# Graph network with routed experts: rank matmuls, row buffers, the store's queue and one message in four

## The edit

In the message stage ScalarE makes the fourth tile of messages of each group, as four scaled copies (one for each head), and VectorE the other three; four semaphores of the score become one. In the dispatch stage the normalized rows have three buffers in place of two, each with its own semaphore; VectorE forms the running sums of the picks before the rank matmuls instead of after the slots; and the ranks of a group come from two matmuls over all its columns. In the expert stage the stores of the tiles are issued by ScalarE, one tile later in its order, in place of SyncE. The combine stage's ring has four buffers in place of six.

```diff
@@ message stage: gather
-                    gather(e, rows, gat_d, s4_msg, G)
+                    gather(e, rows, gat_d, s4_msg, G - 1, s4_last)
@@ message stage: scalar
                     def body(i, q, first, last):
...
                             weigh(i, q)
+                        e.wait_ge(s4_exp, i + 1)
+                        arrived(e, 1, i, q)
+                        for h in range(NHEAD):
+                            ins = s.activation(msg[q % 2][:, G - 1, h * FH:(h + 1) * FH], rows[q][:, G - 1, h * FH:(h + 1) * FH], ACT.Copy,
+                                               scale=msg[q % 2][:, G - 1, D + h:D + h + 1])
+                        ins.then_inc(s4_last, 1)
                         if not last:
                             weigh(i + 1, (q + 1) % DEEP)
                         if not over(i, AHEAD):
                             flip(i + AHEAD, (q + AHEAD) % DEEP)
@@ message stage: tensor
-                            e.wait_ge(s4_msg, i * G + j + 1)
+                            if j < G - 1:
+                                e.wait_ge(s4_msg, i * (G - 1) + j + 1)
+                            else:
+                                e.wait_ge(s4_last, i + 1)
@@ message stage: vector
-                        for j in range(G):
+                        for j in range(G - 1):
                             v.tensor_tensor(hm[:, j, :, :], hr[:, j, :, :],
...
@@ dispatch
+            HELD = 3
...
-                xn4 = [sb(f"xn4_{q}", [P, G, D], ctx=stA) for q in range(2)]
+                xn4 = [sb(f"xn4_{q}", [P, G, D], ctx=stA) for q in range(HELD)]
...
@@ dispatch: tensor
-                            for r in range(nb):
-                                o = bR[:, r * NE:(r + 1) * NE]
-                                m(o, earlier[:, :], both[:, r, :], start=True, stop=False)
-                                for r2 in range(r):
-                                    m(o, ones[:, :], both[:, r2, :], start=False, stop=False)
-                                ins = m(o, ones[:, :], before[:, :], start=False, stop=True)
-                            ins.then_inc(d_rank, 1)
...
+                            o = bR[:, 0:nb * NE]
+                            m(o, earlier[:, :], both[:, 0:nb, :].rearrange("p r x -> p (r x)"), start=True, stop=False)
+                            m(o, ones[:, :], before[:, 0:nb, :].rearrange("p r x -> p (r x)"), start=False, stop=True).then_inc(d_rank, 1)
@@ dispatch: vector
                         def scale(i):
-                            if i >= 2:
-                                e.wait_ge(d_sent, 16 * 2 * G * (i - 1))
+                            if i >= HELD:
+                                e.wait_ge(d_sent[i % HELD], 16 * 2 * G * (i // HELD))
...
-                            v.tensor_tensor(both[:, 0:nb, :], pick[0][:, 0:nb, :], pick[1][:, 0:nb, :], ALU.add).then_inc(d_both, 1)
+                            do(v.tensor_tensor(both[:, 0:nb, :], pick[0][:, 0:nb, :], pick[1][:, 0:nb, :], ALU.add))
+                            if i:
+                                do(v.tensor_copy(before[:, 0, :], before[:, G, :]))
+                            for r in range(nb):
+                                do(v.tensor_tensor(before[:, r + 1, :], before[:, r, :], both[:, r, :], ALU.add))
+                            v.memset(lone[:, :], 0.0).then_inc(d_both, 1)
                             e.wait_ge(d_rank, i + 1)
...
-                            for r in range(nb):
-                                do(v.tensor_tensor(before[:, :], before[:, :], both[:, r, :], ALU.add))
@@ expert tiles: sync
                             if not last:
                                 load(t + 2, q, True)
-                            e.wait_ge(f_yb, t + 1)
-                            e.dma_start(y_d[bass.ds(t * P, P), :], yb[q][:, :]).then_inc(f_out[q], 16)
@@ expert tiles: scalar
+                        def store(t, q):
+                            e.wait_ge(f_yb, t + 1)
+                            e.dma_start(y_d[bass.ds(t * P, P), :], yb[q][:, :]).then_inc(f_out[q], 16)
...
                             if not (last and q == 1):
                                 gelu(t + 1, 1 - q, first)
+                            if not (first and q == 0):
+                                store(t - 1, 1 - q)
@@ combine
-                RING = 6
+                RING = 4
```

More of the change, by code:

```diff
@@ L446, in lo, with gather @@
             return SE[:, bass.ds(i * G + j, 1), 0].bitcast(F32)
-        def gather(e, slot, table, free, each=1):
+        def gather(e, slot, table, free, each=1, last=None):
             for i in range(NG):
@@ L452, in gather @@
                     e.wait_ge(free, (i - DEEP + 1) * each)
+                    if last is not None:
+                        e.wait_ge(last, i - DEEP + 1)
                 for j in range(G):
@@ L569, in build @@
             s4_look = sem("s4_look")
-            s4_z = [sem(f"s4_z{k}") for k in range(4)]
+            s4_z = sem("s4_z")
             s4_exp = sem("s4_exp")
             s4_msg = sem("s4_msg")
+            s4_last = sem("s4_last")
             s4_sum = sem("s4_sum")
@@ L591, in weigh @@
                     def weigh(i, q):
-                        e.wait_ge(s4_z[3], i + 1)
+                        e.wait_ge(s4_z, i * 4 + 4)
                         s.activation(msg[q % 2][:, :, D:MW], z[q % 2][:, :, :], ACT.Exp).then_inc(s4_exp, 1)
@@ L621, in look @@
                         if not early(i, 2):
-                            e.wait_ge(s4_z[2], i - 1)
+                            e.wait_ge(s4_z, i * 4 - 5)
                         for j in range(G):
@@ L664, in score @@
                         e.wait_ge(s4_look, i + 1)
[L665 to L671, removed]
+                        v.tensor_tensor(z[p][:, :, :], look[:, :, 0:NHEAD], rows[q][:, :, D:MW], ALU.add).then_inc(s4_z, 1)
+                        e.wait_ge(s4_z, i * 4 + 1)
+                        v.scalar_tensor_tensor(z[p][:, :, :], z[p][:, :, :], 0.2, z[p][:, :, :], ALU.mult, ALU.max).then_inc(s4_z, 1)
+                        e.wait_ge(s4_z, i * 4 + 2)
+                        v.tensor_tensor(z[p][:, :, :], z[p][:, :, :], look[:, :, NHEAD:2 * NHEAD], ALU.subtract).then_inc(s4_z, 1)
+                        e.wait_ge(s4_z, i * 4 + 3)
+                        v.tensor_scalar(z[p][:, :, :], z[p][:, :, :], 0.0, None, ALU.min).then_inc(s4_z, 1)
                     for i in range(AHEAD):
@@ L1455, in build @@
                 both = sb("both", [P, G, NE], ctx=stA)
-                before = sb("before", [P, NE], ctx=stA)
+                before = sb("before", [P, G + 1, NE], ctx=stA)
                 place = sb("place", [P, G, NE], ctx=stA)
@@ L1468, in build @@
                 none = sb("none", [P, NE], ctx=stA)
+                lone = sb("lone", [P, 1], ctx=stA)
                 past = sb("past", [1, NTILE, NE], ctx=stA)
@@ L1480, in build @@
                 d_slots = sem("d_slots")
-                d_sent = sem("d_sent")
+                d_sent = [sem(f"d_sent{q}") for q in range(HELD)]
+                d_cleared = sem("d_cleared")
                 d_cnt = sem("d_cnt")
@@ L1502, in _ @@
                                     g.indirect_dma_start(out=disp_d, out_offset=bass.IndirectOffsetOnAxis(ap=slots[:, i * G + r, k:k + 1], axis=0),
-                                                         in_=xn4[i % 2][:, r, :], in_offset=None).then_inc(d_sent, 16)
+                                                         in_=xn4[i % HELD][:, r, :], in_offset=None).then_inc(d_sent[i % HELD], 16)
                         e.wait_ge(d_zero, 1)
@@ L1506, in _ @@
                             g.indirect_dma_start(out=disp_d, out_offset=bass.IndirectOffsetOnAxis(ap=zero_slots[:, x_:x_ + 1], axis=0),
-                                                 in_=zero_rows[:, :], in_offset=None).then_inc(d_sent, 16)
-                        e.wait_ge(d_sent, 16 * (2 * NB + NE))
+                                                 in_=zero_rows[:, :], in_offset=None).then_inc(d_cleared, 16)
+                        for q in range(HELD):
+                            e.wait_ge(d_sent[q], 16 * 2 * sum(sizes[q::HELD]))
+                        e.wait_ge(d_cleared, 16 * NE)
                     @block.scalar
@@ L1522, in turn @@
                                 for r in range(sizes[i]):
-                                    ins = nc.tensor.transpose(bH[k][:, r * P:(r + 1) * P], xn4[i % 2][:, r, k * P:(k + 1) * P], ident[:, :])
+                                    ins = nc.tensor.transpose(bH[k][:, r * P:(r + 1) * P], xn4[i % HELD][:, r, k * P:(k + 1) * P], ident[:, :])
                             ins.then_inc(d_T, 1)
@@ L1537, in _ @@
                             e.wait_ge(d_both, i + 1)
-                            for r in range(nb):
-                                o = bR[:, r * NE:(r + 1) * NE]
-                                m(o, earlier[:, :], both[:, r, :], start=True, stop=False)
-                                for r2 in range(r):
```

(30 more changed lines are left out.)

## What the kernel has to compute

```python
# block 1: graph attention, 4 heads of 64
h = (x @ W).reshape(N, 4, 64)
e = leaky_relu(al[row] + ar[col], 0.2)         # one score per edge and head
m = segment_max(e, row)
ex = exp(e - m[row])
msg = (ex / denom[row])[:, :, None] * h[col]   # one message per edge
x = x + segment_sum(msg, row)
...
# block 4: 8 experts, two for each row
top_vals, top_idx = top_k(xn @ Wr + br, 2)
w = softmax(top_vals)
for e in range(8):
    y_e = gelu(xn @ W1[e] + b1[e]) @ W2[e] + b2[e]
    y = y + y_e * w_full[..., e, None]
x = x + y
```

## Where the time went without the edit

| what | value |
|---|---|
| median of 3 runs | 18820.1 us (18819.75 to 18822.29) |
| profiled execution, its own time | 18815.59 us |
| its span in the profile | 18813.8 us |
| TensorE busy, share of the span | 66% |
| VectorE busy | 58% |
| ScalarE busy | 37% |
| GpSimd busy | 18% |
| message stage, first to last gather issue | 2499.6 to 3647.0 us |
| dispatch stage, first to last scatter of rows | 17674.0 to 17932.8 us |
| expert stage, first to last load issue | 17956.2 to 18667.5 us |
| combine stage, first to last gather issue | 18682.8 to 18804.6 us |

### Its profile

One profiled execution on the slowest core, in us unless ns is written; L12 is line 12 of the kernel. 1 busy time (PEld: TensorE's weight loads), 2 busy tenths in 40 slices (PEclk: granted clock), 3 DMA queues, 4 the chain that ended last, 5 costly groups with the idle time before them and its releaser, 6 DMA issues. The chain is left out here.

```text
span 18813.8 us, 642778 instructions
## 1 busy us (share of the span) xinstructions
PE 12406.2 (66%) x240096; PEld 9726.6 (52%) x240097; DVE 10863.1 (58%) x66689; ACT 6927.9 (37%) x36689; POOL 3444.7 (18%) x3746
## 2 busy tenths in 40 slices
PE   0208988667777777777777777777777777355564
PEld 0103345456666666666666666666666666133432
DVE  7307878755555555555555555555555555644422
ACT  0009931144444444444444444444444444100011
POOL 1777766500000000000000000000000000077201
PEclk9999988755555555555555555555555555677698
DMA  0000023300000000000000000000000000033212
GB/s 21 16 2 5 2 68 95 73 7 3 3 3 3 3 3 3 3 3 3 3 3 3 3 3 3 3 3 3 3 3 3 3 3 3 15 105 105 67 41 69
DMA packets 217640, 361.70 MB, mean 19 GB/s; under 512 B 94508, under 2 KB 151808, under 8 KB 214018
## 3 DMA queue, kind: packets, MB, share of 16 engines
q0 software_dynamic: 141456, 251.78, 5.3%
q1 hardware_dynamic: 73330, 71.27, 1.2%
HBM read 272.13 MB, written 50.67 MB: 17 GB/s over the span
## 5 line engine op out<-in xcount | busy, mean ns | idle before, releaser
L887 PE MATMUL bank<-h_parts,w_lo 128*128 128x1 f16 x100000 | 4541.3, 167 | 1668.0 <-DVE h_parts L1003 1668.0
L991 DVE TENSOR_REDUCE gate_in<-bank 128x2 f32<-128x10 f32 x25000 | 3388.6, 166 | 2719.4 <-PE bank L893 2719.4
L887 PEld LDWEIGHTS bank<-h_parts,w_lo 128*128 128x128 f16 x100000 | 3641.5, 105 | 2222.2 <-DVE h_parts L1003 2191.0
L893 PE MATMUL bank<-h_parts,w_hi 128*128 128x2 f16 x100000 | 4207.7, 166 | 0.0
L893 PEld LDWEIGHTS bank<-h_parts,w_hi 128*128 128x128 f16 x100000 | 3632.1, 104 | 0.0
L819 ACT ACTIVATE sig_f<-gate_in 128x2 f32<-128x2 f32 x6250 | 1268.8, 203 | 6095.5 <-DVE gate_in L991 6095.5
L901 PE MATMUL bank<-xp,ident_b 128*128 128x6 bf16 x25000 | 1741.7, 179 | 1652.2 <-DVE gate_in L991 1469.5
L901 PEld LDWEIGHTS bank<-xp,ident_b 128*128 128x128 bf16 x25000 | 1241.8, 109 | 2340.6 <-DVE gate_in L991 2143.4
L867 POOL COPY B<-h_rows 128x256 f32 (+1 forms) x49 | 19.4, 396 | 12091.3 <-DVE h_rows L1004 12091.3
L1003 DVE TENSOR_TENSOR h_parts<-sig_o,tan_c 128x2 f16<-128x2 f32 x6250 | 1028.6, 165 | 1681.1 <-ACT tan_c L827 1681.1
L825 ACT ACTIVATE sig_o<-gate_in 128x2 f32<-128x2 f32 x6250 | 1270.4, 203 | 574.9 <-DVE gate_in L991 3.9
(11 more groups left out here) (312 smaller groups left out, 14306.9 us busy)
## 6 DMA issues: line engine op xcount, KB each, us to landing
xe<-dispatched SPq DMA_DIRECT2D x106, 128.0 KB, 2.0
expert_out<-yb SPq DMA_DIRECT2D x106, 128.0 KB, 1.7
ar_e<-ar_table,SE POOLq DMA_INDIRECT x832
rows<-gat_table,SE POOLq DMA_INDIRECT x832
fe<-feat_table,SE POOLq DMA_INDIRECT x832
sorted_edges<-B POOLq DMA_INDIRECT x782, 2.1
gat_table<-hrow SPq DMA_DIRECT2D x49, 130.0 KB, 2.0
feat_table<-B SPq DMA_DIRECT2D x1, 6272.0 KB, 19.7
```

Source lines behind the costliest of these rows:

```text
L887: m(bG[n][:, h * SUMS:h * SUMS + 1], w_lo[:, k, n * KD + h, :], h_parts[:, k, 0:1], start=False, stop=False, skip_group_check=True)
L893: ins = m(bG[n][:, h * SUMS:h * SUMS + 2], w_hi[:, k, n * KD + h, :], h_parts[:, k, :], start=False, stop=k == KD - 1, skip_group_check=True)
L991: v.tensor_reduce(gate_in[:, n, :], bG[n][:, 0:KD * SUMS].rearrange("p (h c) -> p h c", c=SUMS), AX.X, ALU.add).then_inc(summed[n], 1)
```

## A guess before measuring

Three stages change one after another, so savings add: messages, paced by VectorE, 80 us, dispatch 110 and expert tiles, where TensorE waits for loads, 205; 395 us takes 18,820 to 18,425 us, range 18,360 to 18,520.

## On the chip

The kernel now needs 2.4% less time.

The changed kernel took 18373.93 us (median of 4 runs, 18372.57 to 18378.3) against 18821.19 us for the kernel before in the same comparison: a ratio of 0.9762, 95% interval 0.9745 to 0.9779, 447 us less. The forecast was 18,425 us. The profiled execution took 18372.57 us, its span is 18370.6 us.

What follows compares the result with a forecast made beforehand.

Steps and rivals of the forecast that it cites:

- All three mechanisms: Fewer VectorE message products, a third dispatch buffer with wide rank matmuls, and expert loads freed from stores: 395 us together.
- the messages: Message stage: VectorE sets the pace, loses one of four products per group, and ScalarE has room; 80 us saved.
- the dispatch: Dispatch stage: third buffer removes the scatter wait, two wide matmuls replace 14 narrow; step about 12 us, 110 us saved.
- the expert tiles: Expert stage: with stores on ScalarE, loads run two tiles ahead and most of TensorE's 232.2 us wait goes; 205 us.
- the rest staying as gaps: Expert stage: the part of TensorE's 232.2 us wait for token rows not counted in the 205 us saved.
- The rule: Dispatch: waits of 103.4 and 75.9 us can't both go whole; GpSimd needs about 10 us per group, running sums move ahead.
- The combine's smaller ring: Combine stage: a ring of four still holds nearly 10 us of gathers, GpSimd waited 2.7 us for it; no change.
- The feared way to a slower kernel: Messages: fourth message queues behind ScalarE's copy, TensorE waits 2.2 us more per group, 458 us, about 18,880; slower 0.02.

## Looking back

### Why the prediction was right, and where its sizes were off

The main cause of the measured 447 us is the order of SyncE's queue in the expert stage, 246.5 us of it. Before, the load of a tile stood behind the store of an earlier one, which waited for that tile's result, and landed 2 us after it was issued; TensorE then stood about 2 us in each of 106 tiles. Moving the store out of the load's way ended that. That it is the order and not the issuing engine was shown by giving the stores back to SyncE one tile later, behind the next load: the stage took 474.1 us, against 480.1 with ScalarE's stores and 726.6 before. The Trainium skill ("DMA: Bandwidth & Descriptors", "Issuing engines are not separate DMA queues") says that DMAs of different issuing engines run on the same 16 DMA engines, and that another issuer saves only time on the sequencer. By that rule the change of engine is worth little, and this run agrees: 6 us, in favour of one issuer.

All three mechanisms held, and the sizes were off in each: of the 395 us forecast, the messages were 15 us too high, the dispatch 22 and the expert tiles 42 us too low. These cancel in part, so that 18,374 us still lies inside the range of 18,360 to 18,520, near its fast end; that much is luck.

The prediction rated the expert stage at 205 us: most of the 232.2 us that TensorE waits for token rows, "the rest staying as gaps". The gaps that it left standing were the wrong ones. First, 30.2 us of that wait is one gap ahead of the first tile, when TensorE has nothing to do until its rows are there. It is no queue's fault and stays (30.20 us before, 32.74 after); the first lines of TensorE in the stage, before and after:

```profile
17958.44 0.69 PE L1737 MATMUL bank<-ident,xe 128*128 128x128 f32 x2 [30.20 <-DMA xe<-dispatched]
```

```profile
17761.58 1.49 PE L1756 MATMUL bank<-ident,xe 128*128 128x128 f32 x4 [32.74 <-DMA xe<-dispatched]
```

The short waits between tiles, the other 202 us, went whole. So 205 came near what the waits gave, by a deduction for something else. Second, two terms were not in the sum. The gaps of "issue" that followed the waits fell from 27.1 us to the 5.8 of after; the rows of before, from 17970 to 18670 us:

```profile
L1765 PE MATMUL bank<-W2sb,hT 128*128 x816 | 204.3, 394 | 27.2 <-issue 27.1
...
L1737 PE MATMUL bank<-ident,xe 128*128 128x128 f32 x206 | 45.2, 301 | 201.8 <-DMA xe<-dispatched 201.8
```

And TensorE's recorded busy time fell as well, by 6.77 x 470.9 / 700 - 4.43 x 452.1 / 460 = 0.20 us a tile, at the same clock of 1.00. Idle time gave 2.14 us a tile, so the tile lost 2.34 us, and 105 tiles give the 246.

Dispatch was rated at 110 us, from a step of about 12 us in place of 21, with the 10 us that GpSimd itself needs as a floor; it saved 131.6. The rule held that the two waits (103.4 us for scatters, 75.9 for ranks) cannot both be had whole: together they come to 179. But the step between full groups went from 22.55 us to 10.79: the 21 was a mean that the short last step draws down, and the 12 was set above the floor without a sum of its own. Taken apart, three buffers with the old ranks took 225.1 us for the stage and wide ranks with two buffers 254.0, against 300.7 before and 169.1 with both: 75.6 and 46.7 us alone, 131.6 together. Each part alone shortens the step (22.55 us before, 15.5 with buffers, 18.7 with ranks, 10.79 with both), so scatters and ranks were links of one chain and neither hid behind the other. That both together give 9 us more than the two alone fits the running sums, 0.77 us in each of 12 groups: before, VectorE formed them ahead of its wait for the scatters, where they cost nothing, and in the three other kernels they stand in its chain. This is read from the order of the rows; no run moved the sums alone. What is left of the step is close to GpSimd's own eight scatters, 0.97 us and 0.30 us of issue each, 10.2 us.

The messages were rated at 80 us, from 87 for the product taken off VectorE; they gave 64.6. VectorE did set the pace: its busy time fell from 908.4 / 200 = 4.54 to 845.9 / 200 = 4.23 us a group, and 0.31 us in each of 208 groups is the 65 us that the stage lost. ScalarE did have room: with the fourth product left out altogether the stage took 1249.6 us, against 1247.7 with ScalarE making it. The term that was mis-sized is the product. It was taken as 0.419 us, the mean record of one instruction, times 208. Records of neighbours overlap: before, 800 products were busy for 286.9 us, 1.434 us for four, after, 600 for 219.3 us, 1.097 for three. Taking one of four away is thus worth 0.338 us, 70 us in all. The row of before had most of this: its busy time over its count is 286.9 / 800 = 0.359 us, 75 us in all, and not the mean record. The Trainium skill ("Perfetto Trace Analysis", "Optimizing Scalar/DVE Operations") says that the fixed data-access overhead of a Scalar or Vector instruction shows about twice as long in the profile as it keeps the engine busy, since the write-acknowledgement half overlaps with the next instruction. The trace agrees in kind, with 0.338 us freed for a record of 0.419.

The last 6 us went to VectorE's one-hot tiles, which take more of its time although the single record became shorter. Their rows before and after:

```profile
L651 DVE TENSOR_SCALAR hot<-iota_row,SE 128x128 f32<-128x128 f32 x800 | 179.5, 319 | 0.0
```

```profile
L663 DVE TENSOR_SCALAR hot<-iota_row,SE 128x128 f32<-128x128 f32 x800 | 185.6, 304 | 0.0
```

Four tiles took 179.5 / 200 = 0.898 us and take 185.6 / 200 = 0.928, 0.03 us more in each of 208 groups. With ScalarE's message left out they take 183.8 us, so most of the rise is there without ScalarE's copies; its cause is open.

The combine's smaller ring was rated at nothing and made no difference, 131.0 and 131.1 us. The feared way to a slower kernel, the fourth message stuck behind ScalarE's copy and holding TensorE for 2.2 us a group (a size for which no row was given), did not come: the stage is 1249.6 us without that message and 1247.7 with it.

### What to carry to other kernels

In this kernel a load that nothing else held back stood behind a store that waited for a result, and cost TensorE about 2 us in each of 106 tiles. The cure was to put the store behind the next load, and it worked on SyncE (474.1 us for the stage) as on ScalarE (480.1). Take a wait's total apart before it is counted: one long gap at a stage's border does not go away with the cause of the many short ones. And value an instruction in a run of its like by busy time over count (here 0.359 us), not by its mean record (0.419): taking one of four away freed 0.338.

### What the runs showed of the hardware

Closing the gaps in the expert tiles shortened TensorE's recorded busy time too: 4.56 us of a tile before and 4.35 after, with the same instructions and a granted clock of 1.00 in both stretches. Most of it is overlap. The records of its four groups of matmuls add up to 504.7 us before, for some 103 tiles, and to 505.3 us after, for 104, which is 4.90 and 4.86 us a tile; without gaps the record of one group reaches further into the next. The ends of matmuls are modelled in the profile, so no run tells what the engine itself gained.

GpSimd's gathers of the message stage became longer in the record, 979 ns in the mean after against 952 before, and 982 ns in the run in which ScalarE made no message at all; the median is 946 ns in all three, so it is some of them that became longer. It is not ScalarE's reading, then; what it is stays open. With its issue times GpSimd is occupied for 1026 us of the 1050 after the change, so a further product taken off VectorE may find the gathers in its way; no run tried it.
